# Composing the second mixing right ahead of the last column product, and laying the keys' block diagonal out heads outermost

## The chip, the cores and the metric

The kernel runs on one core of a Trainium2 chip. The metric is the device time of one execution, in microseconds (us). TensorE (PE) multiplies matrices out of SBUF into PSUM, which has eight banks of 128 partitions x 512 fp32 here; VectorE (DVE), ScalarE (ACT) and GpSimd (POOL) do the rest, and SyncE (SP) issues most transfers. Each engine runs its own instructions in order and waits on semaphores.

## The reference, cut to what matters

```python
# x: 32 rows S, 64 places L, 192 channels (12 heads of 16), all float32
q, k, v = x @ w_row.T + b_row                      # row attention: over the 64 places, scores summed over the rows
out = layer_norm(x + softmax(einsum('bsihc,bsjhc->bhij', q, k)) @ v)
q, k, v = out @ w_col.T + b_col                    # column attention: over the 32 rows, for each place l and head
out = layer_norm(out + einsum('bhijl,bjlhd->bilhd', softmax(einsum('bilhc,bjlhc->bhijl', q, k)), v))
X_k = dht(out)                                     # Hartley transform; then two block-diagonal mixings
o1_k, o1_nk = relu(first mixing of X_k and its mirror X_nk, w1, b1)
o2_k  = 0.5*(o1_k@w2[0] - o1_nk@w2[1] + o1_k@w2[1] + o1_nk@w2[0]) + b2[0]
o2_nk = 0.5*(o1_nk@w2[0] - o2_k@w2[1] + o1_nk@w2[1] + o2_k@w2[0]) + b2[1]
result = dht(soft_threshold(o2_k + o2_nk)) / size + out
```

The sum `o2_k + o2_nk` is linear in `o1_k` and `o1_nk`, so one composed matrix per quarter of the channels does it. "Composing the second mixing" is the building of that matrix from the weights: it needs no activations.

## The kernel before

All engines' programs are written out by hand, and each runs in the order written. **Row stage** (L652 to L804 on PE): values, queries and keys, scores over six pairs of heads, softmax, then the row products at L785, twelve matmuls for each half `f` of the tiles. DVE adds each product to `x_nat` (`residual`, L1118), takes the statistics of the layer norm in eight units `u` of two tiles (`LN`; L1123, L1068, L1074), POOL raises to the power -0.5 (L417), DVE makes the shift (`normaliser`, L1077), ACT normalises units 0 to 5 (`ln1`, L520) and DVE 6 and 7 (L1134). PE transposes each unit (L801), and ACT (L526) and DVE (L1167) move the result to `x1t`. In unit 3 of DVE's loop stand `residual(1, 0)`, `(1, 1)` and the shift of unit 2, one behind the other.

`compose_mixing` (L737) issues twelve matmuls into PSUM bank 7: for each of four quarters one at L742, L743 and L745. Before, PE issues it between the two halves of the row products, and ACT copies the result to `mix2c` and `mix2b` ahead of its first `ln1`. They are first read by the second mixing (L968), late in the program.

**Column stage** (from L810): the list `SCHEDULE` sets the order on PE, ACT and DVE, in four quarters `a`. `qk` makes queries and keys (L822, L830), `v` the values (L841), `s` the scores (L864), `pv` the products (L879), `pot` the transposes of the products (L851):

```python
SCHEDULE = [("qk", 0), ("v", 0), ("qk", 1), ("v", 1), ("s", 0), ("qk", 2), ("s", 1), ("pv", 0), ("qk", 3),
            ("pot", 0), ("s", 2), ("v", 2), ("pv", 1), ("s", 3), ("v", 3), ("pv", 2), ("pot", 1), ("pot", 2),
            ("pv", 3), ("pot", 3)]
```

The score matmuls read the keys from `kx`, which is zero except for a block diagonal: the twelve heads lie at partitions 16 apart, so that one matmul serves eight heads. ACT writes the keys to `cl["k0"]` and `cl["qk1"]`, and SP moves each head to its place in `kx` by one DMA of 32 KB (L345), twelve for each quarter; PE waits for all twelve (`ld_kx[a]`) ahead of `s`. In `s`, DVE takes maxima and subtracts (L1188, L1190), ACT exponentiates, DVE transposes (L1196). In `pv`, DVE divides (L1206, L1207); in `pot` it adds `x1t` (L1179). `v` and `pot` results share three banks in a ring with `qk`. Then PE transposes the sums back (L886), and the second layer norm follows (L1230, L459, L584). The `pv` products of quarters 0 to 2 use banks 6 and 7, those of quarter 3 banks 4 and 5.

Of the kernel before, what the change touches and what calls it, by code (L numbers as in the profile page):

```python
# [24 lines left out]
S, L, C = 32, 64, 192  # L25
# [66 lines left out]
def build(nc, d, out):  # L92

    ctx = ExitStack()
    with ctx:
# [31 lines left out]

        x_nat = sb("x_nat", [128, NT, C])
        x1t = sb("x1t", [128, 2, S * L])
        kx = sb("kx", [128, 2, LCH, HEADS, S])  # L130
        vx = sb("vx", [128, 2, 4, 4, HEADS * VE])
        arena = sb("arena", [128, 14848])
        stats = sb("stats", [128, NT, 6])
# [4 lines left out]
        def carve(base, spec):  # L138

            at, got = 0, {}  # L140
            for name, shape in spec:
# [3 lines left out]
                if len(shape) > 1:  # L145
# [23 lines left out]
        lastb = carve(arena, [("z2", [NT, 4, QSTEP]), ("out2", [NT, C]), ("fin", [NT, C]),  # L169
                              ("o1", [4, NF]), ("u", [2, NF]), ("cl", [2, NF])])  # L170
        z2 = lastb["z2"]
        f1 = carve(kx[:, :, :, :, :].rearrange("p a l h j -> p (a l h j)"),
                   [("y1", [2, 2 * NF]), ("p", [NG, 2, 4, QSTEP]), ("a_an", [4, NF])])
        f2 = carve(vx[:, :, :, :, :].rearrange("p a t l v -> p (a t l v)"),
                   [("st", [2, NF]), ("p2", [2, C]), ("uv", [2, 2 * NF])])
# [129 lines left out]
        @block.sync  # L305
        def _(sp):
            def load(name):
                t = EXACT[name]
                full = tuple(slice(None) for _ in t.shape)
                sp.dma_start(t[full], d[name]).then_inc(ld[name], 16)  # L310

            def load_with_bias(name):


                t = EXACT[name]
                sp.dma_start(t[0:CH, :, :], d[name][0:CH]).then_inc(ld[name], 16)
                sp.dma_start(t[CH:CH + 1, :, :], d[name][CH:CH + 1]).then_inc(ld[name], 16)

            load("w_row_v")
            for q in (1, 3):  # L320
                sp.dma_start(r["xt"][:, :, q * TOK:(q + 1) * TOK], d["x_t"][:, :, q * TOK:(q + 1) * TOK])\
                  .then_inc(ld_xt[q], 16)
            load("row_bias")
            load("parity")
            load("ident")
            xn = d["x_nat"].rearrange("(t p) c -> p t c", p=128)
            for q in range(NCH):
                sp.dma_start(x_nat[:, 4 * q:4 * q + 4, :], xn[:, 4 * q:4 * q + 4, :]).then_inc(ld_xn[q], 16)
                if q == 0:
                    load("row_v_bias")  # L330
            load_with_bias("w_qk")
            load_with_bias("w_v")
            for name in LOADS[8:]:
                load(name)

            sp.wait_ge(kx_zero, 1)
            for a in range(NCH):
                sp.wait_ge(cq_act, 3 * a + 2)
                if a >= 2:
                    sp.wait_ge(cs_mm, 4 * (a - 1))  # L340
                for h in range(HEADS):
                    src = cl["k0"][DH * h:DH * h + DH, a % 2, :] if h < 8 else \
                        cl["qk1"][DH * (h - 4):DH * (h - 4) + DH, a % 2, :]
                    p = DH * (h % 8)
                    sp.dma_start(kx[p:p + DH, a % 2, :, h, :], src.rearrange("p (l j) -> p l j", j=S))\  # L345
                      .then_inc(ld_kx[a], 16)

            on = out.rearrange("(t p) c -> p t c", p=128)
            for j in range(8):
                sp.wait_ge(fin_dve, j + 1)  # L350
                t = slice(2 * j, 2 * j + 2)
                sp.dma_start(on[:, t, :], lastb["fin"][:, t, :]).then_inc(stored, 16)
            sp.wait_ge(stored, 16 * 8)
# [120 lines left out]
        def _(act):  # L474
# [31 lines left out]
                    .then_inc(at_act, 1)  # L506
            row_values_out(7)

            act.wait_ge(prep_mm, 1)
            copy(mix2c[:, :, :], pb[7][0:CG, 0:4 * QSTEP].rearrange("p (q c) -> p q c", q=4))  # L510
            for ct in range(2):
                b = 4 * QSTEP + ct
                act.activation(mix2b[:, ct:ct + 1], pb[7][0:CG, b:b + 1], ACT.Identity,
                               bias=cols[:, COL_MB21 + ct:COL_MB21 + ct + 1]).then_inc(prep_act, 1)

            def ln1(u):

                act.wait_ge(nmr1, u + 1)
# [30 lines left out]
            for kind, a in SCHEDULE:  # L549
                if kind == "qk":  # L550
                    if a >= 2:
                        act.wait_ge(cs_mm, 4 * (a - 1))
                        act.wait_ge(ld_kx[a - 2], 16 * HEADS)
                    for j, dst in enumerate((cl["k0"], cl["qk1"], cl["q0"])):
                        act.wait_ge(cq_mm, 3 * a + j + 1)
                        copy(dst[:, a % 2, :], pb[ring_bank["qk", 3 * a + j]][:, :]).then_inc(cq_act, 1)
                    if 1 <= a < NCH - 1:
                        act.wait_ge(cq_mm, 3 * a + 3)
                        leading_bits(a + 1)
                if kind == "v":  # L560

                    if a == 0:
                        act.wait_ge(vx_zero, 1)
                    if a >= 2:
                        act.wait_ge(cpv_mm, 2 * (a - 1))
                    for j in range(2):
                        act.wait_ge(cv_mm, 2 * a + j + 1)
                        for l4 in range(4):
                            p = slice(32 * l4, 32 * l4 + 32)
                            o = copy(vx[p, a % 2, 2 * j:2 * j + 2, l4, :].rearrange("p t (h e) -> p t h e", e=VE)[:, :, :, 0:DH],  # L570
                                     pb[ring_bank["v", 2 * a + j]][p, 0:2 * C]
                                     .rearrange("p (t h e) -> p t h e", t=2, e=DH))
                        o.then_inc(cv_act, 1)
                if kind == "s":
                    for j in range(2):
                        act.wait_ge(cs_sub, 4 * a + 2 * j + 2)
                        e = cl["sc"][:, a % 2, 2 * j:2 * j + 2, :]
                        act.activation(e, e, ACT.Exp).then_inc(cs_exp, 1)  # L578

            act.wait_ge(z2_zero, 1)  # L580
            for u, tiles in enumerate(LN):
# [70 lines left out]
        def _(pe):  # L652
# [127 lines left out]
            for f in range(2):  # L780
                pe.wait_ge(v_act, 4 + 4 * f)
                for h in range(HEADS):
# [3 lines left out]
                                   r["v"][:, 8 * f:8 * f + 8, DH * h:DH * h + DH], start=True, stop=True)  # L786
                    if h % 4 == 3:
                        mm.then_inc(pv_mm, 1)
                if f == 0:
                    compose_mixing()  # L790

            pe.wait_ge(prep_act, 2)
            for u, tiles in enumerate(LN):
                on_dve = 2 * sum(w <= u for w in Z1_DVE)
                if u in Z1_DVE:
# [14 lines left out]
            for kind, a in SCHEDULE:  # L810
# [43 lines left out]
                if kind == "s":  # L854
# [3 lines left out]
                    for t in range(4 * a, 4 * a + 4):  # L858
                        if t >= 3:
                            pe.wait_ge(cs_sub, t - 2)  # L860
                        for src, h0, h1 in ((cl["q0"], 0, 8), (cl["qk1"], 8, 12)):
                            for l4 in range(4):
                                l = (4 * t + l4) % LCH
                                mm = pe.matmul(pb[3 + t % 3][32 * l4:32 * l4 + 32, h0 * S:h1 * S],  # L864
                                               src[:, a % 2, l * S:(l + 1) * S], kx[:, a % 2, l, h0:h1, :],
                                               start=True, stop=True)
                        mm.then_inc(cs_mm, 1)
                if kind == "pv":

                    pe.wait_ge(ct_dve, 2 * a + 2)  # L870
                    pe.wait_ge(cv_act, 2 * a + 2)
                    pe.wait_ge(vx_ones, 4)
# [18 lines left out]
                transpose_sums(t, 0)  # L891
            pe.wait_ge(y2_dve, 2 * NCH)
            for t in range(NT):
                if t >= 4:
                    transpose_sums(t, 0)
                mm = transpose_sums(t, 1)
                if t % 2:
                    mm.then_inc(y2_mm, 1)
# [493 lines left out]
```

## Time and profile before

| | us |
|---|---|
| median of three runs (lowest, highest) | 176.6 (174.74, 176.71) |
| the profiled execution: its own time | 176.2 |
| its span, first to last instruction | 174.3 |
| outside the span | 1.9 |

The profile describes that one execution. Start times below count from the start of its span. "Granted clock" is the share of 2.4 GHz that TensorE was given: 1.00 is 2.4 GHz, 0.50 is 1.2 GHz.

### The profile page before, as it was taken

What the parts mean: (1) busy time and instruction counts of PE and PEld (TensorE: products, weight loads), DVE (VectorE), ACT (ScalarE), POOL (GpSimd) and SP (SyncE); (2) the same over time, 40 slices, a digit from 0 to 9 for tenths busy, and PEclk for the clock granted to TensorE, in tenths of its full rate; (3) what the DMA queues carried; (4) which work ended last, traced back from release to release, by engine and by line L of the source; (5) the groups of instructions that cost most, each with busy time, mean ns of one, the idle gap of its engine ahead of it and who ended that gap; (6) DMA issues with size and microseconds to landing.
All of it is one profiled execution on the core that took longest, in us unless ns stands there. A gap on an engine that the chain in (4) does not pass through costs nothing.

```text
span 174.3 us, 3979 instructions
## 1 busy us (share of the span) xinstructions
PE 157.1 (90%) x1628; PEld 115.1 (66%) x1628; DVE 100.8 (58%) x258; ACT 79.5 (46%) x160; POOL 78.8 (45%) x73
## 2 busy tenths in 40 slices
PE   6799999997994699999899999868699999999892
PEld 2472225776893546886687688656598898489860
DVE  1002463363859910008698999998989614673583
ACT  2022221134059932987825175910799414652510
POOL 8999998850135795023052300400789990000000
PEclk9999999999969659999999999999999999999999
DMA  5999900000000000443243320000000000000037
GB/s 139 330 346 292 229 25 4 0 4 0 0 2 0 4 2 11 52 52 49 31 54 40 49 40 4 4 4 0 2 4 0 0 0 0 4 0 0 0 120 244
DMA packets 20991, 9.32 MB, mean 53 GB/s; under 512 B 14375, under 2 KB 19676, under 8 KB 20973
## 3 DMA queue, kind: packets, MB, share of 16 engines
q1 hardware_dynamic: 20284, 7.72, 19.7%
q10 hardware_dynamic: 688, 1.34, 2.4%
q8 instruction: 13, 0.21, 0.5%
q14 instruction: 6, 0.04, 0.1%
HBM read 5.92 MB, written 1.57 MB: 43 GB/s over the span
## 4 chain that ended last, share of the span: by engine, by line
PE 67%; DVE 14%; ACT 11%; DMA 3%; issue 2%; POOL 2%; POOLq 0%; DVEq 0%
PE bank L822 8%; PE bank L703 6%; PE bank L670 4%; PE bank L830 4%; PE bank L943 4%; PE bank L924 4%; PE bank L785 4%; PE bank L864 3%; PE bank L713 3%; PE bank L733 3%; ACT x1t L526 3%; DVE arena L1179 3%; PE bank L997 3%; DMA arena<-x_t_dram 3%; PE bank L841 3%; PE bank L1045 3%
## 5 line engine op out<-in xcount | busy, mean ns | idle before, releaser
L480 ACT ACTIVATE vx<-bank 32x384 f32<-32x384 f32 (+6 forms) x46 | 22.6, 501 | 15.8 <-PE bank L670 9.9
L1087 DVE TENSOR_SCALAR arena<-bank,row_bias,parity 128x512 f32<-128x512 f32 x12 | 9.2, 806 | 22.7 <-PE bank L713 17.4
L1188 DVE TENSOR_REDUCE w_row_v<-bank 128x12 f32<-128x384 f32 x16 | 8.8, 549 | 19.0 <-PE bank L864 19.0
L430 POOL TENSOR_TENSOR act_split<-x1t,act_split 97x512 fp32r<-97x512 f32 (+1 forms) x6 | 7.7, 1275 | 16.7 <-ACT act_split L480 16.4
L822 PE MATMUL bank<-act_split,table_split 97*128 97x512 f32 (+1 forms) x54 | 13.7, 404 | 0.0
L864 PE MATMUL bank<-kx,arena 128*32 128x256 f32 (+1 forms) x256 | 12.0, 328 | 1.4 <-issue 0.9
L578 ACT ACTIVATE arena<-arena 128x768 f32<-128x768 f32 x8 | 6.8, 845 | 12.2 <-DVE arena L1190 12.2
L417 POOL TENSOR_TENSOR rstd<-var_eps,power 128x2 f32<-128x2 f32 x8 | 5.6, 694 | 14.9 <-DVE var_eps L1074 14.6
L822 PEld LDWEIGHTS bank<-act_split,table_split 97*128 97x128 f32 (+1 forms) x54 | 10.0, 190 | 2.8 <-ACT vx L480 0.4
L864 PEld LDWEIGHTS bank<-kx,arena 128*32 128x32 f32 x256 | 7.8, 109 | 5.6 <-DVE arena L1190 1.4
L841 PE MATMUL bank<-w_v,x1t 97*128 97x192 f32 (+1 forms) x64 | 11.3, 328 | 0.0
L841 PEld LDWEIGHTS bank<-w_v,x1t 97*128 97x128 f32 (+1 forms) x64 | 10.5, 189 | 1.0 <-issue 0.9
L703 PE MATMUL bank<-arena,w_row_qk 128*32 128x512 f32 x96 | 11.1, 596 | 0.0
L584 ACT ACTIVATE arena<-bank,shift,rstd 128x192 f32<-128x192 f32 x16 | 6.9, 509 | 9.3 <-DVE shift L1077 9.2
L493 ACT ACTIVATE arena<-bank,row_bias 128x512 f32<-128x512 f32 x6 | 4.1, 687 | 13.7 <-PE bank L713 8.3
L368 POOL MEMSET kx<- 128x12288 f32 x1 | 10.3, 10342 | 0.1
L459 POOL TENSOR_TENSOR rstd<-var_eps,power 128x2 f32<-128x2 f32 x8 | 5.5, 691 | 10.2 <-DVE var_eps L1074 9.9
L480 ACT ACTIVATE arena<-bank 128x512 f32<-128x512 f32 x12 | 6.9, 596 | 6.9 <-PE bank L830 4.4
L1190 DVE TENSOR_TENSOR arena<-bank,w_row_v 128x384 f32<-128x384 f32 x16 | 8.9, 557 | 0.6
L670 PE MATMUL bank<-w_row_v,arena 128*128 128x192 f32 x32 | 8.1, 392 | 0.9 <-DMA arena<-x_t_dram 0.9
L906 PE MATMUL bank<-w_fwd,arena 128*112 128x102 f32 x64 | 7.3, 268 | 1.6 <-ACT arena L584 1.5
L670 PEld LDWEIGHTS bank<-w_row_v,arena 128*128 128x128 f32 x32 | 6.1, 223 | 3.7 <-issue 3.7
(133 smaller groups left out, 357.1 us busy)
## 6 DMA issues: line engine op xcount, KB each, us to landing
x_nat<-x_nat_dram SPq DMA_DIRECT2D x4, 384.0 KB, 8.3
kx<-arena SPq DMA_DIRECT2D x48, 32.0 KB, 2.2
out_dram<-arena SPq DMA_DIRECT2D x8, 192.0 KB, 2.1
arena<-x_t_dram ACTq DMA_DIRECT2D x2, 512.0 KB, 7.2
arena<-x_t_dram SPq DMA_DIRECT2D x2, 512.0 KB, 8.3
w_row_qk<-w_row_qk_dram ACTq DMA_DIRECT2D x1, 288.0 KB, 7.4
w_qk<-w_qk_dram SPq DMA_DIRECT2D x1, 288.0 KB
w_row_v<-w_row_v_dram SPq DMA_DIRECT2D x1, 192.0 KB, 2.5
```

What stands on the lines that cost most here:

```text
L368: pool.memset(kx[:, :, :, :, :], 0.0).then_inc(kx_zero, 1)
L430: o = pool.tensor_tensor(x_split[k, 1, ct, :], x1t[k, ct, n], x_split[k, 0, ct, :], ALU.subtract)
L480: return act.activation(o, i, ACT.Copy)
L670: return pe.matmul(place(half), r["xt"][:, 0, t * 128:(t + 1) * 128], w_row_v[:, 0, :], start=wide_first, stop=not wide_first)
L703: mm = pe.matmul(banks[which][32 * g:32 * g + 32, :], w_row_qk[:, w0:w0 + 32], r["xt"][:, 0, g * TOK:(g + 1) * TOK], start=wide_first, sto ...
L822: mm = pe.matmul(pb[ring_bank["qk", 3 * a + j]][:, :], w[0:CH + 1 - ct, ct, w0:w0 + 128], x_split[0:CH + 1 - ct, i, ct, :], start=(k == 0) ...
L841: mm = pe.matmul(pb[ring_bank["v", 2 * a + j]][:, i * C:(i + 1) * C], x1t[0:kk, ct, t * 128:(t + 1) * 128], w_v[0:kk, ct, :], start=(ct == ...
L864: mm = pe.matmul(pb[3 + t % 3][32 * l4:32 * l4 + 32, h0 * S:h1 * S], src[:, a % 2, l * S:(l + 1) * S], kx[:, a % 2, l, h0:h1, :], start=Tr ...
L906: mm = pe.matmul(lpb[2 * u + ct][0:CG, j * 6 * KW:(j + 1) * 6 * KW], z2[:, 4 * u + j, 2 * ct:2 * ct + 2, :].rearrange("p q c -> p (q c)")[ ...
L1087: o = dve.tensor_scalar(r["k"][:, p, par, :], pb[(2 * p + 1) % 6][:, :], row_bias[:, PAIRS + p:PAIRS + p + 1], parity[:, par:par + 1], ALU ...
L1188: dve.tensor_reduce(cmax[:, t, :], sc, AX.X, ALU.max).then_inc(cmax_dve, 1)
L1190: dve.tensor_tensor(heads(cl["sc"][:, a % 2, t % 4, :]), sc, wide(t), ALU.subtract).then_inc(cs_sub, 1)
```

## The change

The call of `compose_mixing` moves on PE from between the halves of the row products to the head of the last column product (`pv` of quarter 3), behind a wait for DVE's evacuation of bank 7. ACT's three copies of its result move from ahead of the first `ln1` to behind the whole column stage. PE's wait for these copies moves from the row stage's transposes to the ninth transposed tile of the sums, the first that writes bank 7 again. In `kx` the order of a partition's elements changes from place, head, row to head, place, row: a DMA now writes 512 elements in one run, where it wrote 16 runs of 32, and a score matmul now reads 8 (or 4) runs of 32 elements, 512 elements apart, where it read one run of 256 (or 128). In the diff ACT's copies are shown where they were; the same lines now stand behind ACT's loop over `SCHEDULE`.

```diff
-        kx = sb("kx", [128, 2, LCH, HEADS, S])
+        kx = sb("kx", [128, 2, HEADS, LCH, S])
...
-                    sp.dma_start(kx[p:p + DH, a % 2, :, h, :], src.rearrange("p (l j) -> p l j", j=S))\
+                    sp.dma_start(kx[p:p + DH, a % 2, h, :, :], src.rearrange("p (l j) -> p l j", j=S))\
...
-            act.wait_ge(prep_mm, 1)
-            copy(mix2c[:, :, :], pb[7][0:CG, 0:4 * QSTEP].rearrange("p (q c) -> p q c", q=4))
-            for ct in range(2):
-                b = 4 * QSTEP + ct
-                act.activation(mix2b[:, ct:ct + 1], pb[7][0:CG, b:b + 1], ACT.Identity,
-                               bias=cols[:, COL_MB21 + ct:COL_MB21 + ct + 1]).then_inc(prep_act, 1)
...
-                if f == 0:
-                    compose_mixing()
-
-            pe.wait_ge(prep_act, 2)
...
-                                               src[:, a % 2, l * S:(l + 1) * S], kx[:, a % 2, l, h0:h1, :],
+                                               src[:, a % 2, l * S:(l + 1) * S], kx[:, a % 2, h0:h1, l, :],
...
                 if kind == "pv":
 
+                    if a == NCH - 1:
+                        pe.wait_ge(po_dve, 2 * (NCH - 1))
+                        compose_mixing()
...
             for t in range(NT):
+                if t == 8:
+                    pe.wait_ge(prep_act, 2)
```

In the order of instructions a name in brackets is a semaphore that the instruction waits for. PE's row products before, with the composing between their halves:

```order
L785 MATMUL bank<-vx 128x128 [waits v_act,at_act,at_dve]
L785 MATMUL bank<-vx 128x128 x11
L742 MATMUL bank<-mix_im,mix2t 112x64 [waits prep]
L743 MATMUL bank<-ident,mix2t 112x64
L745 MATMUL bank<-cols,mix_im 64x1
...
L785 MATMUL bank<-vx 128x128 [waits v_act]
L785 MATMUL bank<-vx 128x128 x11
L801 MATMUL bank<-ident,x_nat 96x128 [waits z1_act,prep_act]
```

The same place now (L801 has become L798):

```order
L785 MATMUL bank<-vx 128x128 [waits v_act,at_act,at_dve]
L785 MATMUL bank<-vx 128x128 x11
L785 MATMUL bank<-vx 128x128 [waits v_act]
L785 MATMUL bank<-vx 128x128 x11
L798 MATMUL bank<-ident,x_nat 96x128 [waits z1_act]
```

The two halves follow each other, and the transposes no longer wait for ACT's copies. PE at the end of the column stage before, from `pot` of quarter 2 on:

```order
L851 MATMUL bank<-ident,arena 96x128 [waits po_dve,cv_act]
L851 MATMUL bank<-ident,arena 96x128 x3
L851 MATMUL bank<-ident,arena 96x128 [waits po_dve,y2_dve]
L851 MATMUL bank<-ident,arena 96x128 x3
L879 MATMUL bank<-vx,arena 32x68 [waits vx_ones,cv_act,ct_dve]
L879 MATMUL bank<-vx,arena 32x68 x47
```

The same place now (L851 has become L848):

```order
L848 MATMUL bank<-ident,arena 96x128 [waits po_dve,y2_dve]
L848 MATMUL bank<-ident,arena 96x128 x3
L742 MATMUL bank<-mix_im,mix2t 112x64 [waits prep,po_dve]
L743 MATMUL bank<-ident,mix2t 112x64
L745 MATMUL bank<-cols,mix_im 64x1
...
L879 MATMUL bank<-vx,arena 32x68 [waits vx_ones,cv_act,ct_dve]
L879 MATMUL bank<-vx,arena 32x68 x47
```

Twelve matmuls now stand between `pot` of quarter 2 and the products of quarter 3. SP's transfers of the keys, before (-) and now (+):

```order
 L310 DMA h_inv_sin<-h_inv_sin_dram 128x256
 L310 DMA w_inv<-w_inv_dram 68x128
-L345 DMA kx<-arena 16x16x32 x48
+L345 DMA kx<-arena 16x512 x48
 L352 DMA out_dram<-arena 128x2x192 x8
```

Their number and place stay; only the shape changes.

## Rows read from the trace of the kernel before

**Rows 1.** The page: granted clock in 40 slices; the last chain's shares by engine.
```profile
PEclk9999999999969659999999999999999999999999
...
PE 67%; DVE 14%; ACT 11%; DMA 3%; issue 2%; POOL 2%; POOLq 0%; DVEq 0%
```

**Rows 2.** The last chain, row stage: start us, us, what.
```profile
44.80 0.33 PE bank L742 x2
...
47.74 3.47 PE bank L785 x16
...
52.10 0.99 ACT x_nat L520 x2
...
57.70 3.27 ACT x1t L526 x3
...
61.01 7.41 PE bank L830 x12
```

**Rows 3.** Timeline of the same place; in brackets the engine's idle time before.
```profile
47.67 4.57 PE L785 MATMUL bank<-vx 128*128 128x128 f32 x24
...
48.34 1.86 ACT L520 ACTIVATE x_nat<-x_nat,shift,rstd 128x192 f32<-128x192 f32 x4
...
49.53 0.69 DVE L1118 TENSOR_TENSOR x_nat<-bank,x_nat 128x512 f32<-128x512 f32 x1 [0.77 <-PE bank L785]
...
51.24 0.69 DVE L1118 TENSOR_TENSOR x_nat<-bank,x_nat 128x512 f32<-128x512 f32 x1 [0.86 <-PE bank L785]
...
51.91 0.15 DVE L1077 SCALAR_TENSOR_TENSOR shift<-mean_var,rstd 128x2 f32<-128x2 f32 x1
```

**Rows 4.** Stretches: us, busy PE, PEld, DVE, ACT, POOL, then granted clock, DMA.
```profile
47.00:48.00 1.00, 1.00 (x9) 0.92 (x9) 0.82 (x7) 0.22 (x1) 0.87 (x2) 0.99 0.00 0
48.00:49.00 1.00, 1.00 (x7) 1.00 (x6) 0.76 (x6) 1.00 (x5) 0.70 (x2) 0.50 0.00 0
...
58.00:59.00 1.00, 1.00 (x8) 0.97 (x7) 1.00 (x3) 1.00 (x2) 0.24 (x1) 0.61 0.00 0
...
65.00:66.00 1.00, 1.00 (x3) 0.38 (x2) 0.00 (x0) 0.43 (x1) 0.92 (x2) 0.98 0.00 0
```

**Rows 5.** The keys: chain, SP's timeline, issue times ns (min/median/max), landing us.
```profile
85.44 0.48 issue
85.93 2.98 PE bank L864 x64
...
83.69 0.61 SPq L345 DMA_DIRECT2D kx<-arena  x1
...
L345 SPq DMA_DIRECT2D kx<-arena x48: 586/609/1740, 67.4 to 101.7; - x48
...
L352 SPq DMA_DIRECT2D out_dram<-arena x8: 372/373/411, 167.4 to 171.9; - x8
...
kx<-arena SPq DMA_DIRECT2D x48, 32.0 KB, 2.2
out_dram<-arena SPq DMA_DIRECT2D x8, 192.0 KB, 2.1
```

**Rows 6.** Timeline of the end of the column stage.
```profile
114.06 1.08 PE L851 MATMUL bank<-ident,arena 128*96 128x128 f32 x8 [1.34 <-ACT vx L480]
...
115.07 1.64 PE L879 MATMUL bank<-vx,arena 128*32 128x68 f32 x96
116.60 0.28 DVE L1206 RECIPROCAL w_row_v<-bank 128x24 f32<-128x24 f32 x1
...
117.62 0.61 PE L851 MATMUL bank<-ident,arena 128*96 128x128 f32 x4 [0.92 <-DVE arena L1207]
...
120.25 2.53 PE L886 MATMUL bank<-ident,arena 96*128 96x96 f32 x28 [0.33 <-DVE arena L1179]
```

**Rows 7.** Matmuls by line: duration ns (min/median/max), first and last start.
```profile
L785 PE MATMUL bank<-vx x48: 274/275/422, 41.9 to 52.0; 128*128 128x128 f32 x48
...
L733 PE MATMUL bank<-arena x96: 272/273/323, 26.8 to 35.1; 128*64 128x128 f32 x96
...
L864 PE MATMUL bank<-kx,arena x256: 271/324/404, 78.0 to 106.6; 128*32 128x256 f32 x64, 128*32 128x128 f32 x64
```

More of the change, by code:

```diff
@@ L171, in build @@
         z2 = lastb["z2"]
-        f1 = carve(kx[:, :, :, :, :].rearrange("p a l h j -> p (a l h j)"),
+        f1 = carve(kx[:, :, :, :, :].rearrange("p a h l j -> p (a h l j)"),
                    [("y1", [2, 2 * NF]), ("p", [NG, 2, 4, QSTEP]), ("a_an", [4, NF])])
@@ L578, in _ @@
                         act.activation(e, e, ACT.Exp).then_inc(cs_exp, 1)
+            act.wait_ge(prep_mm, 1)
+            copy(mix2c[:, :, :], pb[7][0:CG, 0:4 * QSTEP].rearrange("p (q c) -> p q c", q=4))
+            for ct in range(2):
+                b = 4 * QSTEP + ct
+                act.activation(mix2b[:, ct:ct + 1], pb[7][0:CG, b:b + 1], ACT.Identity,
+                               bias=cols[:, COL_MB21 + ct:COL_MB21 + ct + 1]).then_inc(prep_act, 1)
             act.wait_ge(z2_zero, 1)
```

## The prediction

> **What bounds the kernel now.** I read the page first, then the chain of work that ended last, then the timelines of the three places that the change touches. PE holds 67% of the last chain, and its clock falls in only one part, between about 48 and 65 us [rows 1]. The three places differ in what ends last there.
>
> At 41 to 61 us, in the row stage, the chain runs through PE's row products, the twelve composing matmuls between them, the second half of the products, DVE's last additions, and then ACT, which has work without a gap from 52.10 us until the first queries can start at 61.01 [rows 2]. The row to look at is DVE's: it waits 0.77 us and 0.86 us for the second half of the products before it can make the shift that ACT's row at 52.10 needs [rows 2, 3].
>
> From 61 to 95 us PE itself is the chain, with one hole: 0.48 us in front of the scores of quarter 1 at 85.93 [rows 5]. From 95 to 120 us DVE and ACT carry the chain; PE is late only where it waits for them: 1.34 us until 114.06, when ACT's last evacuation lets both the transposes of quarter 2 and the products of quarter 3 go [rows 6].
>
> **Part 1, taken out of the row stage.** The composing takes 47.74 - 44.80 = 2.94 us of PE [rows 2]. Without it the second half of the row products starts 2.94 us earlier, that is at 44.80 in place of 47.74. In DVE's order the first thing that reads it comes only 0.77 us before 49.53, at 48.76 [rows 3]; by then the four matmuls which that read needs have had nearly 4 us. So not 2.94 us but DVE's waits are what can be won: 0.77 + 0.86 = 1.63 us stand ahead of the shift at 51.91 [rows 3]. ACT can use it: the two units it normalises from 48.34 for 1.86 us are done at 50.20 [rows 3], and it starts earlier itself without the three copies, so the shift at 51.91 - 1.63 = 50.28 finds it free. From there its work is gapless to the first queries [rows 2]. **Gain 1.6 us.** The removed wait for the copies was not late: PE's next work needed ACT's normalised tiles anyway.
>
> What could eat it is PE's transposes in between. They are behind the products, wait for ACT's tiles and have 2.94 us more room than before, so they cost nothing unless the clock makes them slow (a rival below).
>
> **Part 2, the keys.** The same 48 DMAs are issued, but each partition's 2 KB goes in one run in place of sixteen. PE's hole of 0.48 us is a wait for the twelfth of them: it is issued at 83.69, lands by the median 2.2 us later, at 85.9, and the scores start at 85.93 [rows 5]. The issuing is the larger half. One of them holds SP for 609 ns, where SP's nearest row of a transfer with long runs, the output's, holds it for 373 ns [rows 5]. Taking 373, twelve of them save 12 x 0.236 = 2.8 us, over five times the hole. If the issue stays at 609 ns and only the landing falls, from 2.2 us to the 2.1 us of the output's transfers [rows 5], 0.1 us is won; if nothing changes, nothing. I take the whole hole, since the row that has long runs is the nearest: **gain 0.5 us** (ends 0 and 0.5). It passes on, because the hole and the scores behind it are on the chain [rows 5]. The other three quarters' keys stop nobody on the chain. A transfer's price also stands in the Trainium skill, in "DMA: Bandwidth & Descriptors", under "Anatomy of one DMA — SWDGE (gpsimd) path": about 2.0 us plus bytes over 436 GB/s, most of it the wait for the receipt. For 32 KB that is an estimate of 2.1 us whatever the runs, so by that rule alone only 0.1 of the hole's 0.48 us would go and the forecast would be 0.4 us higher; the issue times of SP, which that price leaves out, are why I don't follow it.
>
> The score matmuls now read runs of 32 elements. No row has this form; the nearest is the row product at L785, which reads eight runs of 16 elements out of the values: 275 ns, against 273 ns at L733, where the runs are of 64 [rows 7]. Both stream 128 columns. So I take 0, and the other end is a rival.
>
> **Part 3, put into the column stage.** Before, the products of quarter 3 follow the transposes of quarter 2 at once, at 115.07, and take 1.64 us; DVE reads their first half [rows 6]. It is ready by 1.64 / 2 = 0.82 us after 115.07, at 115.89, while DVE, busy with quarter 2, comes to it at 116.60 [rows 6]: 0.71 us of cover. The composing now stands in front of the products and takes the same 2.94 us. PE's idle 1.34 us before 114.06 can't take it in, because in PE's order it lies behind the transposes of quarter 2, which are what PE waits with. So DVE gets the first half at 118.83 in place of 116.60: 2.94 - 0.71 = **2.2 us lost**. Everything from there, the last transposes at 117.62 and the sums at 120.25 [rows 6], hangs on DVE's two divisions and moves by the same.
>
> The added wait for bank 7 is free: the transposes just ahead wait for the same two evacuations of quarter 2. ACT's three copies come while ACT waits for the second layer norm; the ninth transposed tile, which waits for them, stands behind 16 transposes that themselves wait for DVE. Both 0.
>
> **Part 4, the clock.** In the row stage the granted clock was 0.99 until 48 us and 0.50 straight behind the composing, although PE had an instruction in every moment of it [rows 4]. These are the levels 2.4 and 1.2 GHz. A matmul of the second half then took up to 422 ns against 275 [rows 7]. In the new place the composing stands between 1.34 us of idleness and the gaps of the last transposes, so a fall there is more likely than not. What would then be slower on the chain: the first half of the products (0.82 us), the next transposes (0.61 us, mostly beside DVE's work, so 0.3) and the first sums (0.4 of the 2.53 us at 120.25) [rows 6], together 1.5 us. At 422 / 275 = 1.53 times they cost 0.8 us more, at the half rate 1.5 us. I take **1.0 us lost**; the low end is 0 (no fall), the high end 2.5 with a third of the composing itself slowed.
>
> The clock's second fall, at 58 us, covers the first queries until 65 us [rows 4]. Part 1 doesn't remove its cause, PE's sparse transposes, and may bring it sooner. From 61.01 to 65 us is 4 us at half rate, which is 2.0 us lost already now. If the queries find the full clock, 2.0 us are won; if they run low for the length of the whole stretch from 58.2 to 65, 6.8 us (0.61 is the mean of a slice that fell at 58.2), 1.4 us are lost. I take no change.
>
> **The sum**, against the profiled execution's 176.2 us, which lies 0.4 us under the median of 176.6: 176.2 - 1.6 - 0.5 + 2.2 + 1.0 = **177.3 us**.
>
> **The rivals.**
>
> *The clock holds behind the composing.* The parts balance: 176.2 - 1.6 - 0.5 + 2.2 = 176.3 us. For it speaks that in the column stage the clock stays full through gaps as long as 1.34 us [rows 1, 6]; against it the fall behind the same twelve matmuls [rows 4]. Chance 0.25, beside 0.46 for the forecast.
>
> *The first queries find the full clock.* The two halves of the row products now follow each other; if a full clock lasted from there, the 2.0 us above come back: 177.3 - 2.0 = 175.3, or 174.3 with the clock held at the composing too. Against it: the long sparse stretch stays. Chance 0.12.
>
> *The composing is covered.* If PE did it in its idle time before 114.06, the loss would shrink by 1.34 to 0.9 us, and with the clock high everywhere the time is 176.2 - 1.6 - 0.5 + 0.9 - 2.0 = 173.0, about 2% faster. The order of PE's instructions speaks against it. Chance 0.03.
>
> *The row stage's gain doesn't arrive*, because a low clock stretches the transposes until ACT waits for them: the gain of 1.6 us is gone, 178.9 us. ACT's row from 57.70 was gapless with the clock low from 58.2 on [rows 2, 4], which speaks against it. Chance 0.08.
>
> *Slower: the scattered runs slow the score matmuls.* The scores of quarters 0 and 1 are on the chain for 2.98 us each [rows 5]; at half the rate they cost 6.0 us, and the time is 183.3 us. It passes 180.1 us, 2% over the median, from 1.5 times the present durations on (2.8 of 6.0 us). Against it stands the equal rate of the two forms above [rows 7]. Chance 0.06.
>
> **How the numbers follow.** The likeliest is the forecast, 177.3 us. The low end of the range, 174.3, is the full clock at the queries with the composing's clock held; the high end, 179.0, is the lost row gain (178.9), the composing slowed by the clock (178.8) or the queries low for longer (178.7). Outside lie the score matmuls, the covered composing, and a part of the forecast's own spread, about 0.15 in all. Within 2%, which is about what a measurement of this kernel can tell from no change, means 173.1 to 180.1 us: 0.87. Faster has the covered composing and a piece of the full clock, 0.05; slower the score matmuls and the worst clock, 0.08.
>
> **What would show it.** DVE's additions of the second half without waits and ACT's shift near 50.3 us; the first queries at about 59.4 us; no hole before the scores of quarter 1, and far fewer packets under 512 bytes; then DVE waiting some 2.2 us for PE ahead of the last divisions, and a lower clock in the slices behind the composing. The score matmuls keep their median of 324 ns over both widths [rows 7]. I am wrong if DVE doesn't wait there, if the queries' clock is not low, or if the score stages grow.

## The result: 177.82 us, slower

The changed kernel takes 177.82 us (median of 20 runs, 175.82 to 180.41) against 176.62 us before (20 runs, 173.07 to 179.73). The ratio is 1.0156, 95% interval [1.0108, 1.0205], which is 2.8 us [1.9, 3.6]; the forecast was 177.3 us, 0.7 us over the median shown of before. Ratios here compare the undisturbed runs of each kernel (those within 1.5% of its fastest), medians are of all runs, so the two need not agree: by medians the loss is 1.2 us. The profiled execution took 176.42 us, its span 174.5 us: it is one of the shorter ones, and shows less of the loss than the ratio does.

The page of the changed kernel, to be held against [rows 1] (granted clock in 40 slices):

```profile
PEclk9999999999996999999999999969879999999998
```

The clock falls once in the row stage, where [rows 1] has a longer trough, and now in two more places, in slice 26 (from 113 us) and in slices 28 and 29 (122 to 131 us). Timeline of the row stage, which answers to [rows 2, 3]:

```profile
39.99 5.62 PE L785 MATMUL bank<-vx 128*128 128x128 f32 x48 [0.96 <-DVE vx L1110]
...
46.81 0.68 DVE L1120 TENSOR_TENSOR x_nat<-bank,x_nat 128x512 f32<-128x512 f32 x1
...
47.57 0.66 DVE L1120 TENSOR_TENSOR x_nat<-bank,x_nat 128x512 f32<-128x512 f32 x1
...
48.28 0.68 DVE L1120 TENSOR_TENSOR x_nat<-bank,x_nat 128x512 f32<-128x512 f32 x1
48.40 0.98 ACT L513 ACTIVATE x_nat<-x_nat,shift,rstd 128x192 f32<-128x192 f32 x2 [0.40 <-DVE shift L1079]
...
54.03 2.79 PE L798 MATMUL bank<-ident,x_nat 128*96 128x128 f32 x12 [0.20 <-ACT x_nat L513]
56.43 1.23 ACT L519 ACTIVATE x1t<-bank,cols 96x512 f32<-96x512 f32 x1 [0.32 <-PE bank L798]
57.71 4.57 PE L827 MATMUL bank<-x1t,w_qk 97*128 97x512 f32 x10 [0.89 <-ACT x1t L519]
```

DVE's additions have lost both waits of [rows 3]. The row products begin at 39.99 us (before 41.86), so the first queries, at 57.71 in place of 61.01, come 17.72 us behind them where it was 19.15: 1.4 us less. Stretches of the same place and of the column stage's end (columns as in [rows 4]; the granted clock is the third number from the right):

```profile
53.00:54.00 1.00, 0.67 (x4) 0.39 (x4) 0.93 (x5) 1.00 (x4) 0.69 (x1) 0.82 0.00 0
54.00:55.00 1.00, 0.97 (x5) 0.93 (x6) 1.00 (x3) 1.00 (x2) 0.25 (x1) 0.50 0.00 0
...
58.00:59.00 1.00, 1.00 (x3) 0.39 (x3) 0.03 (x1) 0.89 (x2) 1.00 (x1) 1.00 0.00 0
...
114.00:115.00 1.00, 1.00 (x64) 0.98 (x67) 0.00 (x0) 0.69 (x3) 0.00 (x0) 1.00 0.00 0
115.00:116.00 1.00, 1.00 (x49) 0.92 (x37) 0.83 (x2) 0.00 (x0) 0.00 (x0) 0.54 0.07 16
116.00:117.00 1.00, 1.00 (x12) 0.64 (x4) 0.78 (x3) 0.00 (x0) 0.00 (x0) 0.50 0.00 0
```

The first queries now run at the full clock and take 5.3 us instead of 7.3. The low clock stands behind the composing instead. Keys, for [rows 5]: the scores on PE, then issue times (ns) and landing (us):

```profile
80.09 2.99 PE L861 MATMUL bank<-kx,arena 128*32 128x256 f32 x64
...
90.86 2.98 PE L861 MATMUL bank<-kx,arena 128*32 128x256 f32 x64 [0.86 <-issue]
...
99.99 1.29 PE L861 MATMUL bank<-kx,arena 128*32 128x256 f32 x24 [1.78 <-issue]
```

```profile
L345 SPq DMA_DIRECT2D kx<-arena x48: 507/590/1717, 62.1 to 97.8; - x48
...
kx<-arena SPq DMA_DIRECT2D x48, 32.0 KB, 2.0
```

The hole before the scores of quarter 1 is gone, but quarters 2 and 3 have new ones of 0.86 and 1.78 us. One issue still holds SP for 590 ns (609 before). The last issue is at 97.79 us, 2.0 us later it has landed, and at 99.99 the scores of quarter 3 start. Packets under 512 bytes fell from 14375 to 2086. The end of the column stage, for [rows 6]:

```profile
110.13 1.08 PE L848 MATMUL bank<-ident,arena 128*96 128x128 f32 x8 [1.34 <-ACT vx L480]
111.14 0.41 PE L742 MATMUL bank<-mix_im,mix2t 48*112 48x64 f32 x2
...
113.87 0.27 PE L745 MATMUL bank<-cols,mix_im 48*64 48x1 f32 x2
114.07 2.10 PE L879 MATMUL bank<-vx,arena 128*32 128x68 f32 x96
...
115.13 0.31 DVE L1208 RECIPROCAL w_row_v<-bank 128x24 f32<-128x24 f32 x1 [2.41 <-PE bank L879]
...
116.22 0.31 DVE L1208 RECIPROCAL w_row_v<-bank 128x24 f32<-128x24 f32 x1 [0.18 <-PE bank L879]
...
119.45 2.53 PE L886 MATMUL bank<-ident,arena 96*128 96x96 f32 x28 [0.49 <-DVE arena L1181]
```

From the transposes of quarter 2 to the sums it is 9.32 us, 6.19 in [rows 6]: 3.1 us more. Split at the same starts, the two profiled executions differ so: until the row products -1.9 us (ahead of all that the change touches), to the queries -1.4, to the scores of quarter 1 -2.5 (clock 2.0, hole 0.48), to the transposes of quarter 2 +1.9 (mostly the new holes), to the sums +3.1, behind them +1.0 (the forward transform's matmuls take 8.47 us against 7.38, the clock having fallen again at 125 us). The score matmuls kept their times [rows 7]:

```profile
L861 PE MATMUL bank<-kx,arena x256: 271/324/404, 72.8 to 102.7; 128*32 128x256 f32 x64, 128*32 128x128 f32 x64
```

### The profile page after: what moved, and what is told of

Read it like the earlier page. It is cut to its first block, busy times and chain, and to the rows that moved or that the text cites. A ratio compares the mean times of both kernels' runs of the same rounds, so it can differ in the third digit from the quotient of the medians.

```text
span 174.5 us, 3979 instructions
## 1 busy us (share of the span) xinstructions
PE 155.1 (89%) x1628; PEld 113.5 (65%) x1628; DVE 102.1 (59%) x258; ACT 79.7 (46%) x160; POOL 78.8 (45%) x73
## 2 busy tenths in 40 slices
DMA packets 9470, 9.32 MB, mean 53 GB/s; under 512 B 2086, under 2 KB 7387, under 8 KB 9452
## 3 DMA queue, kind: packets, MB, share of 16 engines
q10 hardware_dynamic: 688, 1.34, 2.5%
## 4 chain that ended last, share of the span: by engine, by line
PE 39%; DVE 5%; ACT 4%; issue 3%; POOL 0%; DVEq 0%; ACTq 0%; POOLq 0%
PE bank L908 4%; PE bank L945 4%; PE bank L926 3%; PE bank L999 3%; PE bank L1047 3%; ACT vx L480 3%; PE bank L819 3%; PE bank L848 2%; PE bank L957 2%; PE bank L861 2%; PE bank L987 2%; PE bank L879 2%; PE bank L1029 2%; PE bank L838 2%; DVE arena L1192 1%
## 5 line engine op out<-in xcount | busy, mean ns | idle before, releaser
L430 POOL TENSOR_TENSOR act_split<-x1t,act_split 97x512 fp32r<-97x512 f32 (+1 forms) x6 | 7.6, 1272 | 15.4 <-ACT act_split L480 15.1
L703 PE MATMUL bank<-arena,w_row_qk 128*32 128x512 f32 x96 | 11.1, 596 | 0.0
L798 PE MATMUL bank<-ident,x_nat 128*96 128x128 f32 x32 | 6.0, 337 | 5.2 <-ACT x_nat L513 5.2
L908 PE MATMUL bank<-w_fwd,arena 128*112 128x102 f32 x64 | 8.4, 302 | 1.6 <-ACT arena L584 1.5
L908 PEld LDWEIGHTS bank<-w_fwd,arena 128*112 128x112 f32 x64 | 8.1, 215 | 1.9 <-issue 1.7
```

The source lines that it names most:

```text
L430: o = pool.tensor_tensor(x_split[k, 1, ct, :], x1t[k, ct, n], x_split[k, 0, ct, :], ALU.subtract)
L703: mm = pe.matmul(banks[which][32 * g:32 * g + 32, :], w_row_qk[:, w0:w0 + 32], r["xt"][:, 0, g * TOK:(g + 1) * TOK], start=wide_first, sto ...
L908: mm = pe.matmul(lpb[2 * u + ct][0:CG, j * 6 * KW:(j + 1) * 6 * KW], z2[:, 4 * u + j, 2 * ct:2 * ct + 2, :].rearrange("p q c -> p (q c)")[ ...
```

## The experiments

"Low clock" below is the time that PE spent at the lower of its two levels, worked out for each run from its span and mean granted clock (span x (1 - clock) x 2).

**First group: which part loses?** Beside the changed kernel again, each half alone, and the composing in a third place.

e0_after, the changed kernel once more. 

> The changed kernel once more, beside its two halves. From the two traces so far: slower by 0.5 to 2% (1 to 3 us), since the row stage wins about 2 us, the composing costs DVE 2.4 us of waiting in front of the last division, and the clock falls behind it.

178.62 us (6 runs) against 176.32, ratio 1.0195 [1.0097, 1.0292]: the loss repeats.

e1_keys, the layout alone:

```diff
-        kx = sb("kx", [128, 2, LCH, HEADS, S])
+        kx = sb("kx", [128, 2, HEADS, LCH, S])
```

> Only the keys' layout is changed; the composing stays between the row products. Theory A (the loss is the composing's new place): within 0.5% of the kernel before, as SP still needs about 0.59 us for each of the 48 transfers, and the score matmuls keep their 324 ns; the hole before the scores of quarter 1 may vanish (0.5 us). Theory B (the layout costs): 1 to 2% slower, with holes before the scores of quarters 2 and 3 on DVE's path. Theory C (the clock's chances alone): within 0.5%.

175.98 us (12 runs) against the same 176.32, 0.9945 [0.9876, 1.0014]. The layout costs nothing that can be told.

e2_move, the move alone, without the layout (the copies move as in the change):

```diff
-                if f == 0:
-                    compose_mixing()
...
+                    if a == NCH - 1:
+                        pe.wait_ge(po_dve, 2 * (NCH - 1))
+                        compose_mixing()
```

> Only the composing is moved; the keys keep their layout. Theory A: as the whole change, 0.5 to 2% slower; DVE waits 2.2 to 2.5 us before the last division, and the granted clock falls behind the composing. Theory B: within 0.5% of the kernel before, since the row stage's gain and the composing's cost cancel. Theory C: slower by as much as the low stretches are longer, with DVE's wait paid back by the row stage.

178.65 us (7 runs), 1.0174 [1.0076, 1.0272]. The move makes the loss, 3.1 us [1.3, 4.8].

e3_hidden, new layout, composing between the transposes of units 2 and 3 of the first layer norm, where PE waits for ACT, its copies ahead of the column stage:

```diff
             for u, tiles in enumerate(LN):
+                if u == 3:
+                    pe.wait_ge(x1_act, 2)
+                    compose_mixing()
```

> The whole change, but the composing stands on PE between the transposes of units 2 and 3 of the first layer norm, into the same bank behind ACT's evacuation of it, and ACT copies the result ahead of the column stage, where it waits for PE. Theory A: 2.4 us plus 1 to 1.5 us of low clock less than the changed kernel, so 1 to 2% faster than the kernel before (174 us or less). Theory B: the layout still costs, so about as the kernel before or 0.5% slower. Theory C: faster by more than A says if the composing keeps the clock up until the queries, which then save up to 2 us more.

176.86 us (12 runs), 1.009 [1.0031, 1.0149]: missed. Its timeline shows the composing at the low clock (0.63 us for the first pair where [rows 2] has 0.33) and the transposes late behind it:

```profile
52.73 0.63 PE L742 MATMUL bank<-mix_im,mix2t 48*112 48x64 f32 x2 [1.46 <-ACT x1t L519]
...
57.66 4.50 PE L801 MATMUL bank<-ident,x_nat 128*96 128x128 f32 x20
58.36 1.25 ACT L519 ACTIVATE x1t<-bank,cols 96x512 f32<-96x512 f32 x1 [3.19 <-PE bank L801]
```

Work of 2.94 us took 4.93 there. An idle gap at a low clock is not the room that it looks.

**Second group: the prices one by one.** f1_twice, before with a second composing at the new place:

```diff
+                    if a == NCH - 1:
+                        pe.wait_ge(po_dve, 2 * (NCH - 1))
+                        compose_mixing(first=False)
```

> The kernel before, with the composing issued a second time in the new place, ahead of the last column product; its first result is the one that is used. This is the price of the new place alone. Theory A (DVE's wait and the clock behind it): 2.2 to 2.5 us of waiting plus 1 to 1.5 us of low clock, 3.2 to 4 us, 1.8 to 2.3% slower. Theory D (only DVE's wait counts): 2.2 to 2.5 us, 1.3 to 1.4%.

180.34 us (6 runs) against 175.80, 1.0159 [1.0052, 1.0266]: between the two theories' values, and the interval reaches both.

f2_dense, the same place, four wide matmuls in place of the twelve small ones:

```diff
+                        for cols_n in (512, 512, 512, 224):
+                            pe.matmul(pb[7][:, 0:cols_n], ident[:, :], x_nat[...][:, 0:cols_n], ...)
```

> As the kernel with the second composing, but in place of its twelve small matmuls PE runs four wide ones (512, 512, 512 and 224 columns) that take about the same 2.9 us and whose result nobody reads. Theory A: the clock does not fall there, so 2.2 to 2.5 us slower than before (1.3 to 1.4%), 1 us or more less than the second composing. Theory D: the same as the second composing.

178.12 us (6 runs), 1.0146 [1.0076, 1.0216]. The stretch that holds the wide matmuls and the products, and the same of f1_twice:

```profile
115.00:116.00 1.00, 1.00 (x4) 0.46 (x3) 1.00 (x2) 0.00 (x0) 0.00 (x0) 1.00 0.00 0
116.00:117.00 1.00, 1.00 (x4) 0.49 (x3) 0.33 (x1) 0.00 (x0) 0.00 (x0) 1.00 0.00 0
117.00:118.00 1.00, 1.00 (x23) 0.51 (x25) 0.00 (x0) 0.00 (x0) 0.00 (x0) 1.00 0.00 0
```

```profile
115.00:116.00 1.00, 1.00 (x9) 0.92 (x8) 0.61 (x1) 0.00 (x0) 0.00 (x0) 0.70 0.00 0
116.00:117.00 1.00, 1.00 (x7) 0.87 (x6) 0.00 (x0) 0.00 (x0) 0.00 (x0) 0.50 0.00 0
117.00:118.00 1.00, 1.00 (x10) 0.87 (x10) 0.00 (x0) 0.00 (x0) 0.00 (x0) 0.50 0.00 0
```

PE is busy all the time in both. Behind the wide matmuls the clock stays full (mean low clock of the runs 11.6 us, of before 11.0); in f1_twice it is low (15.4 us). Full clock or not, 3.1 us of work in this place costs time: 2.6 us [1.3, 3.8]. The two ratios don't tell the clock's price apart from nothing; what it costs is seen in single profiles only, below.

f3_none, before without composing (GpSimd writes zeros instead, so the output lacks the second mixing):

```diff
+            link(pool.memset(mix2c[:, :, :], 0.0))
+            pool.memset(mix2b[:, :], 0.0).then_inc(prep_mm, 1)
...
-                if f == 0:
-                    compose_mixing()
```

> The kernel before without the composing and without ACT's copies of it: GpSimd sets the second mixing's matrix and bias to zero instead, so the output lacks the second mixing. This is what the old place costs. Theory A: 1.6 to 2.2 us faster (0.9 to 1.3%), DVE's additions of the second half no longer wait. Theory E (the low clock of the sparse stretch eats the gain): within 0.5% of before, with the first queries low for longer.

174.91 us (12 runs), 0.9965 [0.992, 1.001], 0.6 us by the ratio. Theory A missed; theory E has the size right, but not the cause: the row stage did win, 17.75 us from row products to queries against 19.15, and the queries began at the full clock (to the scores of quarter 0 15.48 us, before 17.03). Then PE stood 1.98 us for the keys of quarter 3. That made theory K, below.

f4_behind, new layout, composing straight behind the second half of the row products, transposes on other banks, copies in the column stage:

```diff
-            return pb[(6, 4, 0, 2)[q] + ct]
+            return pb[(4, 0, 2, 4)[q] + ct]
...
-            pe.wait_ge(prep_act, 2)
+            compose_mixing()
```

> The keys' new layout, and the composing straight behind the second half of the row products, ahead of the transposes; the transposes use other banks, so that bank 7 keeps the result until ACT copies it in the column stage, where ACT waits for PE. Theory A: DVE's waits are gone as in the changed kernel, nothing is put into the column stage: 1.2 to 1.6 us and the layout's 0.5 us faster than before, 1 to 1.2%. Theory E: the transposes behind it run at the low clock and ACT waits for them, so 0 to 0.5% faster only.

172.90 us (6 runs), 0.9891 [0.9826, 0.9956], as theory A had it: 2.9 us under the median of before, better than both kernels.

**Third group: what of f4_behind wins?** g1 puts its banks into the changed kernel, g3 into the kernel before; g2 is f4_behind with the old layout:

```diff
-            return pb[(6, 4, 0, 2)[q] + ct]
+            return pb[(4, 0, 2, 4)[q] + ct]
...
+                if u == 6:
+                    pe.wait_ge(x1_act, 2)
```

```diff
-        kx = sb("kx", [128, 2, HEADS, LCH, S])
+        kx = sb("kx", [128, 2, LCH, HEADS, S])
```

> The changed kernel, with one thing more: the row stage's transposes use the banks of f4_behind (units 0 and 1 in banks 4 and 5 in place of 6 and 7, the last two units in banks 4 and 5 again, behind the first evacuation). The composing stays ahead of the last column product. It tells whether f4_behind won by the place of the composing or by its banks. Place theory: the banks cost and give nothing, so about as the changed kernel, ratio to the kernel before 1.01 to 1.02 (177.5 to 179 us). Banks theory: the transposes start and end earlier by these banks, so the ratio falls to 1.00 or under.

177.20 us (6 runs) against 175.74, 1.0232 [1.0104, 1.0361].

> f4_behind with the key layout of the kernel before: composing straight behind the second half of the row products, its copies in the column stage, nothing else. Place theory: the layout is worth nothing (e1_keys was 0.9945, not distinct from 1), ratio 0.985 to 0.995. If the new layout is a part of what f4_behind won, this one is nearer to 1: 0.995 to 1.00.

175.03 us (12 runs), 1.0073 [1.0013, 1.0134], with the median 0.7 us under that of before: both expectations missed, and nothing won that can be told. Its trace has PE waiting 0.55 and 1.28 us for the keys of quarters 2 and 3, where f4_behind has 0 and 0.69.

> The kernel before with the row transposes on the banks of f4_behind and nothing else; composing and its copies stay where they were. Place theory: 1.00, within half a per cent. Banks theory: 0.985 to 0.995, as f4_behind.

175.38 us (12 runs), 1.004 [0.9953, 1.0126]. The banks don't do it, as the place theory had it; but the place alone doesn't either. Placing and layout together won in f4_behind, a single set of 6 runs; how much each gives there stays open.

**Fourth group: do the keys' transfers eat the gain?** Theory K: SP's issuing, 48 times some 0.6 us, paces the column stage as soon as that starts early. Theory C: only the clock. ScalarE's queue took the keys of heads 8 to 11 of every quarter:

```diff
-                for h in range(HEADS):
+                for h in range(8):
...
+                    for h in range(8, HEADS):
+                        act.dma_start(kx[...], cl["qk1"][...]).then_inc(ld_kx[a], 16)
```

in the kernel before (h1), the changed one (h2), f3_none (h3) and f4_behind (h4).

> The kernel before, with the keys' transfers of heads 8 to 11 of each quarter issued by ScalarE's queue in place of SyncE's; SyncE keeps eight of twelve. Theory K (SyncE's issuing paces the column stage when it starts early): in the kernel before PE stands only 0.48 and 0.42 us for keys, so up to 0.9 us are won, less what ScalarE's own issuing costs: ratio 0.994 to 1.002. Theory C (only the clock): the same or a little slower, 1.000 to 1.005.

> The changed kernel with the same division of the keys' transfers over two queues. Theory K: the 0.86 and 1.78 us ahead of the scores of quarters 2 and 3 vanish, so 1.5 to 2.6 us are won against the changed kernel, ratio to the kernel before 1.000 to 1.008. Theory C: as the changed kernel, 1.012 to 1.020.

> f3_none (no composing, output lacks the second mixing) with the keys' transfers over two queues. Theory K: the 1.98 us ahead of the scores of quarter 3 vanish and the row stage's gain comes through, ratio 0.983 to 0.990. Theory C: as f3_none, 0.992 to 1.001.

> f4_behind (composing behind the second half of the row products, late copies, new key layout) with the keys' transfers over two queues. Its trace had one wait for keys, 0.69 us. Theory K: up to 0.7 us under f4_behind, ratio 0.982 to 0.990. Theory C: as f4_behind, 0.986 to 0.996.

185.29, 186.92, 183.96 and 181.36 us (6 runs each) against 175.67; ratios 1.0588, 1.0709, 1.0475, 1.0384. All missed, and for a reason of the experiment's own. ScalarE's timeline in h2_after_two:

```profile
74.98 2.45 ACTq L555 DMA_DIRECT2D kx<-arena  x4
77.48 1.15 ACT L480 ACTIVATE act_split<-x1t 97x512 fp32r<-97x512 f32 x2 [2.53 <-issue]
```

Four issues hold ScalarE for 2.5 us, and behind them stand its copies to `act_split`, for which GpSimd and then PE wait (1.59 us ahead of the queries at 81.44 us). These four runs say nothing of K.

**Fifth group: issues only where ScalarE is idle.** ScalarE issues two of quarter 2, behind the copies to `act_split`, and four of quarter 3, ahead of its 4 us without work; i1 is the kernel before with it, i2 the changed one, i3 f3_none:

```diff
-                for h in range(HEADS):
+                for h in range(HEADS - (0, 0, 2, 4)[a]):
...
+                    if a >= 2:
+                        for h in range(HEADS - (2, 4)[a - 2], HEADS):
+                            act.dma_start(kx[...], cl["qk1"][...]).then_inc(ld_kx[a], 16)
```

> The kernel before; of the keys' transfers ScalarE's queue issues two of quarter 2 (behind the split copies) and four of quarter 3, SyncE the rest. Theory K: PE stood only 0.42 us for the keys of quarter 3, so 0 to 0.5 us are won: ratio 0.996 to 1.002. Theory C: no change, 0.998 to 1.004.

174.78 us (12 runs) against 176.42, 0.998 [0.9919, 1.0041].

> The changed kernel with the same late issues by ScalarE. Theory K: of the 0.86 and 1.78 us ahead of the scores of quarters 2 and 3 most goes, 1.5 to 2.6 us, so the ratio to the kernel before falls from 1.0156 to between 1.000 and 1.007. Theory C: it stays between 1.012 and 1.020.

177.95 us (6 runs), 1.0212 [1.012, 1.0304]: just above theory C's values, far from K's.

> f3_none (no composing, output lacks the second mixing) with the same late issues by ScalarE. Theory K: the 1.98 us ahead of the scores of quarter 3 go, ratio 0.983 to 0.990. Theory C: as f3_none, 0.992 to 1.001.

173.28 us (12 runs), 0.9908 [0.9834, 0.9982]; its ratio lies between the two theories' values, and the interval reaches both. In all three traces PE no longer waits for the keys of quarters 2 and 3. For the changed kernel K falls as the cause of the loss: its holes are gone, and it is as slow as ever. Where the time goes instead, its timeline shows:

```profile
113.18 0.53 PE L748 MATMUL bank<-mix_im,mix2t 48*112 48x64 f32 x2
...
114.31 0.63 PE L748 MATMUL bank<-mix_im,mix2t 48*112 48x64 f32 x2
...
115.54 2.95 PE L885 MATMUL bank<-vx,arena 128*32 128x68 f32 x96
...
117.27 0.31 DVE L1214 RECIPROCAL w_row_v<-bank 128x24 f32<-128x24 f32 x1 [3.98 <-PE bank L885]
```

```profile
112.00:113.00 1.00, 1.00 (x11) 0.85 (x9) 1.00 (x2) 0.00 (x0) 0.00 (x0) 1.00 0.00 0
113.00:114.00 1.00, 1.00 (x7) 0.88 (x6) 0.29 (x1) 0.00 (x0) 0.00 (x0) 0.66 0.00 0
114.00:115.00 1.00, 1.00 (x7) 0.97 (x6) 0.00 (x0) 0.00 (x0) 0.00 (x0) 0.50 0.00 0
```

The clock falls inside the composing, not behind it. Composing and products take 3.83 + 2.95 us where the profile of the changed kernel has 2.93 + 2.10, and DVE waits 3.98 us in place of 2.41. The other profiles with a composing here read the same way: DVE waits 4.11 us in e0_after, 4.08 in f1_twice, 5.51 in e2_move (all of it at the low clock), and 2.70 in g1_after_banks, where the twelve matmuls keep the full clock. With the wide matmuls of f2_dense, at the full clock, it waits 2.41 us. The rows of e2_move, then of f2_dense:

```profile
116.15 0.63 PE L742 MATMUL bank<-mix_im,mix2t 48*112 48x64 f32 x2
...
121.08 2.95 PE L879 MATMUL bank<-vx,arena 128*32 128x68 f32 x96
122.81 0.31 DVE L1208 RECIPROCAL w_row_v<-bank 128x24 f32<-128x24 f32 x1 [5.51 <-PE bank L879]
```

```profile
117.68 1.63 PE L883 MATMUL bank<-vx,arena 128*32 128x68 f32 x96
118.73 0.31 DVE L1210 RECIPROCAL w_row_v<-bank 128x24 f32<-128x24 f32 x1 [2.41 <-PE bank L883]
```

## Why the prediction was wrong

**The step that failed is Part 4, the clock:** "I take 1.0 us lost", with 2.5 as the high end "with a third of the composing itself slowed". It let the clock fall behind the composing, as in [rows 4], and priced what stands behind it. In four of the six profiles that have the twelve matmuls there, the fall did not come behind them but within them (e0_after, f1_twice, i2_after_late) or ahead of them (e2_move). DVE's wait, the term that sets the end, is then 4.0 to 5.5 us against the 2.2 of Part 3, so 1.8 to 3.3 us for that alone. The profiled execution of the changed kernel happens to be one of the two where the fall came late (2.41 us); read alone it confirms Part 3.

With the slower transposes and sums the term measures so. From the transposes of quarter 2 to the sums it is 6.19 us in the kernel before and 8.70 in f2_dense at the full clock, 2.5 us of work in place of Part 3's 2.2. It is 9.32 and 9.59 us in the changed kernel's profile and g1_after_banks, 10.91 to 10.96 in e0_after, f1_twice and i2_after_late, and 12.61 in e2_move: held against f2_dense, the low clock costs 0.6 and 0.9 us in two of them and 2.2 to 3.9 us in four, where Part 4 has 1.0. In all six it falls once more behind the sums, and the forward transform's first matmuls take 8.36 to 8.48 us instead of 7.38, 1.0 to 1.1 us for which Part 4 has no term (three profiles without a composing here show 8.15 to 8.48 too). Nor does the composing alone bring the clock down at this place: of nine profiles without it here (the fourth group left out), e1_keys and e3_hidden also have a fall there, of 3.4 us.

The runs without a trace point the same way, more weakly. In 99 runs of the kernel before the span grows by 0.25 us per us of low clock (correlation 0.73). 37 of these runs have less than 8.5 us of it, the mean being 11.1; of 51 runs of the kernels that compose here (the changed kernel, e0, e2, f1, g1, i2) only one has, and the mean is 16.0. The 4.9 us between the means cost 1.2 us by that slope, about the forecast's 1.0, so the profiles say more than the runs bear out. The sum stood on one execution of before with some 10 us of low clock already in it, and took that for the kernel. The slope is a correlation, not a test; that the move makes the loss is shown by e2_move against e1_keys, that the clock makes what goes beyond Part 3's 2.2 us is not.

That 177.3 us came within 0.5 us of the median is partly luck. In the changed kernel's profile two things that the sum doesn't have, an earlier start of the row products (1.9 us) and the queries' full clock (2.0 us), made up for two others, new holes and a dearer end.

The other terms:

- *Part 1, row stage, gain 1.6 us:* right. The waits went, the first queries came 17.72 us behind the first products, 1.4 us earlier than before (1.4 to 1.7 in the other four profiles with the move). By medians, with the keys out of the way, leaving out the composing gave 1.5 us (i3 against i1). The rival that the gain doesn't arrive was not it, though in f3_none PE lost it again to keys.
- *Part 2, keys, gain 0.5 us:* the hole named did go, but not for the reason given, and others came. The issue time that I took, 373 ns, did not come: 590 ns stayed. Twelve issues shorter by 19 ns and a landing shorter by 0.2 us give some 0.4 us (an estimate from these rows), most of the hole; all seven profiles with the new layout are without it, six of nine with the old one have 0.12 to 0.61 us (the fourth group left out). "The other three quarters' keys stop nobody on the chain" held for the kernel before, but not for the changed one: with the column stage starting earlier, SP's issues came too late for quarters 2 and 3, 0.86 and 1.78 us. By the estimate from the Trainium skill ("DMA: Bandwidth & Descriptors", "Anatomy of one DMA — SWDGE (gpsimd) path"), which I did not follow, a transfer of 32 KB lands in 2.1 us whatever its runs. The trace agrees within 0.1 us, with 2.0 us for one run per partition and 2.2 for sixteen; these transfers are SyncE's, not GpSimd's. The new holes do cost time: from the first queries to the transposes of quarter 2 it is 52.42 us in the changed kernel's profile and 51.21 in e0_after, 50.68 in i2_after_late, which has none. Yet i2_after_late is as slow, with 17.8 us of low clock where the changed kernel has 15.6, so they are not the whole loss; how much of it they make stays open.
- *Part 3, composing at the column end, 2.2 us:* right for the full clock. DVE waited 2.41 and then 0.18 us, 2.70 and 0.39 in g1_after_banks; ScalarE's copies cost nothing. Wide matmuls of 3.1 us, at full clock, cost 2.6 us [1.3, 3.8]. With the clock in it, i2_after_late stands 4.7 us over i3_none_late by medians, where Parts 3 and 4 had 3.2; the two differ in the key layout as well, which e1_keys shows not to cost.
- *The queries' clock,* "no change": wrong in the profiled execution, where they ran at full clock and 2.0 us came back, a rival of mine at 0.12. With that rival the sum would have been 175.3; the rest of the profile took it away again. It is not clearly the change's doing: in three of six profiles with the composing between the row products (f1_twice, f2_dense, g3_before_banks) the queries run at full clock too, and in e2_move, with the move, they don't at first.
- *Score matmuls slowed:* no, 324 ns as before.

Of the three signs that I named as proof against me, one was seen, the queries' clock, and it pointed to a faster kernel. The loss came with the move, and in four of six profiles the clock there cost more than I had allowed.

## What to carry to other kernels

Work taken out of one critical place and put into another costs what its clock makes of it there: price moved small matmuls at both levels of the clock, from their own first instruction on, and not only the work behind them. Read the clock of several executions of the kernel before; one profiled execution is one draw. And before counting a gain as passing on, look at the queue that would have to deliver earlier: here 48 issues on one queue took 36 us from the first to the end of the last, while the four score stages that they feed began within 27 us (72.76 to 99.99).

## What was not expected of the hardware

- An issue of a DMA between parts of SBUF holds SP for 590 ns with one 2 KB run per partition and 609 ns with sixteen of 128 bytes; the longest single issue took 1.3 to 2.1 us in all profiles but one (0.96 in h2_after_two). From ScalarE's queue it was 614 ns in h2_after_two (medians of 612 to 693 in the others). The landing differed by 0.2 us (2.0 against 2.2).
- The granted clock fell to half in stretches in which PE had an instruction at every moment and those were small (f1_twice, i2_after_late), and held in the same place under four wide matmuls (f2_dense). In e2_move it fell at 114.4 us, as PE began again after 1.34 us without work; the five other profiles with the composing there have the same pause and no fall right behind it.
- Runs of the kernel before on one core spread from 172.5 to 179.8 us, and low clock between 3.4 us and over 20 us goes with it (correlation 0.73).
